# Two Fourier layers on one core: the second pass's modes by channel group in memory, and transfers of 17 or 33 partitions split

## The chip, the cores and the metric

The kernel runs on one core of a Trainium2 chip. The metric is the device time of one execution in microseconds (us); lower is better. All numbers of the trace come from one profiled execution.

## The reference

Two layers are applied to eight images of 256 x 256 points with 64 channels, in 32-bit floats. Both normalize their input over groups of two channels (`_gn`) and add their result to it.

```python
# layer 0: low modes (16 x 16 at the top and at the bottom), a 64 x 64 residual product, silu
res = X @ W_res + b_res
X_ft = jnp.fft.rfft2(Xc, s=(r, r), norm='ortho')
top = jnp.einsum('bixy,ioxy->boxy', X_ft[:, :, :modes, :modes], w0)
bot = jnp.einsum('bixy,ioxy->boxy', X_ft[:, :, r - modes:, :modes], w1)
Xo = jnp.fft.irfft2(out_ft, s=(r, r), norm='ortho')
return jax.nn.silu(Xo + res)
# layer 1: 32 x 17 modes, nothing else
Yf = Yf.at[:, :M0F, :M1].set(jnp.einsum('xyij,bxyj->bxyi', kernel[:M0F, :M1], Xf[:, :M0F, :M1]))
Yf = Yf.at[:, -M0B:, :M1].set(jnp.einsum('xyij,bxyj->bxyi', kernel[-M0B:, :M1], Xf[:, -M0B:, :M1]))
return jnp.fft.irfftn(Yf, axes=(-3, -2), s=(s1, s2), norm='forward')
# together
x = x + _L0_conv_ref(_gn(x), ...)
x = x + _L1_conv_ref(_gn(x), ...)
```

## The kernel before

The transforms are matrix products with tables of sines and cosines, so only the low modes are ever computed. The work is done in five stages, one after the other.

**First pass** (`forward0`). The images are read in 128 chunks of 1 MB (16 a sample). TensorE (PE) makes the modes of layer 0 from them, and the other engines sum squares for the normalization.

**First mixing** (`mix_modes`). For each of 16 columns of modes, TensorE multiplies by the weights, and SP and ACT store the result into the scratch `y0` in memory, in pieces of four rows of modes. `y0` is ordered as plane (real, imaginary), sample, column, channel group, row, channel of the group: `y0 = scratch("y0", [RI, B, L0.KY, L0.NG, ROWS, L0.CG])`. There are four channel groups of 16 channels, and 33 rows.

**Second pass** (`pixels0`). It goes over the 128 chunks again, in 16 halves of samples of 8 chunks each (`UNIT`), and makes layer 0's output. For a half, the inverse transform along one axis (`Inverse.tensor`, L663, tile `b_pg`) turns the modes `b_y` into `b_g`; it is done in four rounds, in the half before. For each of a chunk's four steps TensorE makes the inverse along the other axis (L703) and the residual product from a transposed copy of the image (`b_xt`, L884), ACT applies silu, GpSimd (POOL) adds the image (L951), and SP stores the sum to the scratch `x1`. TensorE then makes layer 1's forward transform along the rows of the new chunk (L857); its 33 rows for each of two column blocks stand in `b_ts`, on partitions 0 to 32 and 64 to 96, and are stored to the scratch `t` (`t_store`, L802). After each half, at its successor's third chunk, SP loads that half of `t` back with the axes exchanged (`u_load`, L809), and TensorE makes the modes of layer 1 from it.

The modes of the next sample are loaded by `Inverse.load` (L642), on SP's queue, at the sixth and the seventh chunk of each sample's first half (`MODES_IN = {5: (0, 1), 6: (2, 3)}`): for each of four channel groups, 32 partitions (two planes of 16 columns), four transfers of 33, 31, 33 and 1 rows, which put together the 98 rows that L703 multiplies. Sample 0's are loaded at the stage's start, half of them by SP and half by ACT.

**Second mixing** and **last pass** (`pixels1`). The modes of layer 1 go to the scratch `y1`. The last pass reads the chunks of `x1` (16 slots, tile `x_x`, L1025), adds the inverse transform (L1078 for one axis into `p_g`, L1105 for the other, L1181 the sum) and stores the output (L1136). Its modes are loaded by `InverseWhole.load` (L1049) with 17 partitions to a transfer (17 columns; two planes, two channel groups): four transfers for sample 0 ahead of the x loads, and four for samples 1 to 7 together behind the ninth x load.

What sets the order is each engine's own list of instructions. SP issues nearly all transfers, in the order in which they stand, and waits in between for semaphores: while one instruction of SP waits or is held, nothing behind it is issued. A chunk's turn on SP in the second pass is: store of x1 (L797), a load of xt (L786), the load of x two chunks ahead (L782, after a wait at L826 for the store that frees the slot), the mode load where there is one, the stores of t, a load of xt.

Of the kernel before, what the change touches and what calls it, by code (L numbers as in the profile page):

```python
# [617 lines left out]
class Inverse:  # L618
# [9 lines left out]
        self.summed, self.hi, self.lo = t.sem("g_summed"), t.sem("g_hi"), t.sem("g_lo")  # L628
        self.tick = t.sem("g_tick")

    LOADS = 4

    def load(self, sp, b, tiles):

        lay = self.lay
        if not is_first(b):
            sp.wait_ge(self.summed, lay.RR * HALF * b)
        for g in tiles:
            src = self.y_dram[:, b, :, g]
            y = self.y[lay.GP * g:lay.GP * g + lay.KYR]  # L640
            for dst, rows in ((0, slice(0, ROWS)), (ROWS, slice(1, 1 + LOW - ROWS)), (LOW, slice(0, ROWS)), (LOW + ROWS, slice(ROWS - 1, ROWS))):
                sp.dma_start(y[:, dst:dst + rows.stop - rows.start], src[:, :, rows]).then_inc(self.loaded, 16)  # L642

    def round(self, b, half, r):
        return self.lay.RR * (HALF * b + half) + r
# [6 lines left out]

    def tensor(self, pe, r, b, half):
        lay = self.lay
        pe.wait_ge(self.loaded, 16 * self.LOADS * lay.NG * (b + 1))
        free = lay.NG * (self.round(b, half, r) + 1) - 4
        if not (isinstance(free, int) and free <= 0):
            pe.wait_ge(self.lo, free)
        settle(pe, self.tick)
        for cc in range(GC):  # L660
            for g in range(lay.NG):
                rows = slice(lay.GP * g, lay.GP * g + lay.KYR)
                mm = self.nc.tensor.matmul(self.bank(r, g)[0:KG, cc * P:(cc + 1) * P], self.y[rows, :, GC * r + cc],  # L663
                                           self.tab[rows, half * P:(half + 1) * P], start=True, stop=True, skip_group_check=True)
        mm.then_inc(self.summed, 1)
# [59 lines left out]
def pixels0(nc, lay, k, x_dram, xt_dram, y_dram, x1_dram, t_dram, u_dram, spectrum, sq):  # L725
# [3 lines left out]
    STEPS = UNIT * SB  # L729
    SUB = 4  # L730
    TSLOTS, LAG = 8, 2
    MODES_IN = {5: (0, 1), 6: (2, 3)}
    with Tiles(nc, "b") as t:
        x = t.sb("x", [P, SLOTS, J, WC * C])
        sl = t.sb("sl", [P, SB, BANK])
# [42 lines left out]
        with nc.Block() as block:  # L778
            @block.sync
            def _(sp):  # L780
                def load(b, n):
                    sp.dma_start(x[:, n % SLOTS], x_dram[b, n]).then_inc(loaded[n % SLOTS], 16)  # L782

                def xt_load(b, n, a):
                    m = BLK * n + a
                    sp.dma_start(xt[:, m % TSLOTS], xt_dram[b, n, :, a]).then_inc(xt_loaded[m % TSLOTS], 16)  # L786

                def xt_next(b, n, a):

                    v, m = divmod(BLK * (PER * b + n) + a + TSLOTS, BLK * PER)  # L790
                    if v < B:
                        sp.wait_ge(pixels, J * (BLK * (PER * b + n) + a + 1))
                        xt_load(v, m // BLK, m % BLK)

                def x1_store(b, n):
                    sp.wait_ge(added, 2 * (PER * b + n + 1))
                    sp.dma_start(x1_dram[b, n], x[:, n % SLOTS].rearrange("p j w -> p (j w)")).then_inc(x1_stored[n % SLOTS], 16)  # L797

                def t_store(b, n):
                    sp.wait_ge(t_copied, PER * b + n + 1)  # L800
                    for a in range(BLK):
                        sp.dma_start(t_dram[b][:, BLK * n + a], ts[RP * a:RP * a + ROWS, n % 2]).then_inc(t_stored[n % 2], 16)  # L802

                def u_load(b, w):
                    sp.wait_ge(t_stored[0], 16 * (PER * b + UNIT * (w + 1)))
                    sp.wait_ge(t_stored[1], 16 * (PER * b + UNIT * (w + 1)))
                    if w == 0 and not is_first(b):
                        sp.wait_ge(modes, 2 * b)
                    sp.dma_start(u[:, w], u_dram[b, w]).then_inc(u_loaded, 16)  # L809

                def body(b, half, after, new):
                    first = is_first(b)
                    for s in range(UNIT):
                        n = UNIT * half + s
                        before = (b, n - 1) if n else (b - 1, PER - 1)
                        if s == 2 and not (first and half == 0):
                            u_load(b if half else b - 1, 1 - half)
                        if not (first and n == 0):
                            x1_store(*before)
                        xt_next(b, n, 0)  # L820
                        v, ahead = divmod(PER * b + n + SLOTS - LAG, PER)
                        if v < B and not (first and n < LAG):
                            used = PER * b + n - LAG
                            sp.wait_ge(summed, used + 1)
                            sp.wait_ge(squared, 2 * (used + 1))
                            sp.wait_ge(x1_stored[used % SLOTS], 16 * (used // SLOTS) + 16)  # L826
                            load(v, ahead)
                        if s in MODES_IN and new is not None:
                            G.load(sp, new, MODES_IN[s])
                        if not (first and n == 0):  # L830
                            t_store(*before)
                        xt_next(b, n, 1)

                G.load(sp, 0, range(0, lay.NG, 2))
                for m in range(TSLOTS):
                    xt_load(0, m // BLK, m % BLK)
                    if m % BLK:
                        load(0, m // BLK)
                units_in_line(sp, body)
                x1_store(B - 1, PER - 1)  # L840
                t_store(B - 1, PER - 1)
                u_load(B - 1, 1)
                for s in range(SLOTS):
                    sp.wait_ge(x1_stored[s], 16 * (NCH // SLOTS))
# [55 lines left out]

            @block.scalar
            def _(act):
                G.load(act, 0, range(1, lay.NG, 2))
                G.first_scalar(act)

                def square(b, half, s, a):
# [6 lines left out]
                def t_copy(b, half, s):  # L913
                    n = chunk(b, half, s)
                    act.wait_ge(summed, n + 1)
                    if not (isinstance(n, int) and n < 2):
                        act.wait_ge(t_stored[s % 2], 16 * PER * b + 16 * UNIT * half + 32 * (s // 2))
                    nc.scalar.activation(ts[:, s % 2], tp[:], ACT.Copy).then_inc(t_copied, 1)

                def later(b, half, i, first):  # L920
# [107 lines left out]
class InverseWhole:  # L1028
# [15 lines left out]
    def load(self, eng, samples, loaded):  # L1044
        lay = self.lay
        for g in range(lay.NG):
            for i in range(RI):
                first = lay.GP * g + lay.KY * i
                eng.dma_start(self.y[first:first + lay.KY, samples].rearrange("p b r c -> p b (r c)"),  # L1049
                              self.y_dram[i, samples, :, g].rearrange("b y r c -> y b (r c)")).then_inc(loaded, 16)  # L1050

    def round(self, b, half, r):
        return self.RR * (HALF * b + half) + r
# [7 lines left out]
    def tensor(self, pe, r, b, half):  # L1061
        lay = self.lay
        if is_first(b):
            pe.wait_ge(self.cleared, 1)
            pe.wait_ge(self.loaded[0], 16 * RI * lay.NG)
        else:
            pe.wait_ge(self.loaded[1], 16 * RI * lay.NG)
        free = lay.NG * (self.round(b, half, r) + 1) - 4
        if not (isinstance(free, int) and free <= 0):
            pe.wait_ge(self.copied, free)  # L1070
# [129 lines left out]
def build(nc, d, out):  # L1200
# [2 lines left out]
        return nc.dram_tensor(name, shape, F32, kind="Internal").ap()  # L1203

    t1 = scratch("t1", [B, ROWS, W, C])
    y0 = scratch("y0", [RI, B, L0.KY, L0.NG, ROWS, L0.CG])
    y1 = scratch("y1", [RI, B, L1.KY, L1.NG, ROWS, L1.CG])
    x1 = scratch("x1", [B, PER, P, J, WC * C])
    by_row = lambda a: a.rearrange("i b y g r c -> (i b) y g r c")

    with Tiles(nc, "k") as t:
        k = {"ident": t.sb("ident", [P, P]), "rows_h": t.sb("rows_h", [P, J * RP]), "inv_h": t.sb("inv_h", [KG, H], F32R),
# [7 lines left out]
        with Tiles(nc, "w0") as tw:  # L1220
            spectrum, sq = tw.sb("spectrum", [P, B, L0.S]), tw.sb("sq", [P, B, C])
            arena = tw.sb("arena", [P, Weights0.PARTS, KN * L0.KYR * C // Weights0.PARTS])
            x = arena[:, 3].rearrange("p (s j w) -> p s j w", s=SLOTS, j=J)
            x_loaded = tw.sems("x_loaded", SLOTS)
            wt = Weights0(nc, tw, arena, d["w0"])
            forward0(nc, d, L0, k, arena, x, x_loaded, d["x"], spectrum, sq, wt)
            mix_modes(nc, L0, "m0", k, sq, spectrum, by_row(y0), wt)
        with Tiles(nc, "x1") as tx:
            with Tiles(nc, "s1") as ts:
                spectrum, sq = ts.sb("spectrum", [P, B, L1.S]), ts.sb("sq", [P, B, C])  # L1230
                pixels0(nc, L0, k, d["x"], d["xt"], y0, x1, t1.rearrange("b r (v w) c -> b r v (w c)", w=WB),
                        t1.rearrange("b r (v p) c -> b v p r c", p=P), spectrum, sq)
                mix_modes(nc, L1, "m1", k, sq, spectrum, by_row(y1), Weights1(nc, d["w1"]))
            pixels1(nc, L1, k, Stream(tx, x1), 0, y1, out)


# [24 lines left out]
```

## Time and profile before

| | us |
|---|---|
| median of 3 runs (2630.93 to 2642.23) | 2632.01 |
| the profiled execution's own time | 2631.27 |
| its span, first to last instruction | 2629.5 |
| TensorE (PE) busy | 2181.4 (83%) |
| VectorE (DVE) busy | 1442.6 (55%) |
| ScalarE (ACT) busy | 1132.5 (43%) |
| GpSimd (POOL) busy | 900.1 (34%) |
| moved by DMA | 892.41 MB, 339 GB/s over the span |

SP stands for SyncE; its instructions are issues of transfers and waits and are not counted as busy. The busy share is an average over five stages. The DMA share of a stretch is the mean over 16 DMA engines of the time that their packets took, so it can come out a little over 1. A time in brackets behind an instruction is how long its engine was idle before it, and what ended that. In rows of SP's queue the time of a group of issues runs from its first to the end of its last. Tiles carry the letter of their stage: `b_` the second pass, `p_` the last pass, `m_` a mixing.

### The profile page before, as it was taken

To read this page: it belongs to the slowest core of one execution; us is meant where nothing else is said; L and a number is where in the kernel's file an instruction comes from. 1 tells how busy PE (TensorE), PEld (TensorE's weight loads), DVE (VectorE), ACT (ScalarE), POOL (GpSimd) and SP (SyncE) were. 2 spreads that over 40 slices of the span, in tenths; PEclk is the share of its full clock that TensorE was granted. 3 is DMA by queue.
4 is the path that set the end of the run, shared out by engine and by line. 5 is a ranking of instruction groups with operands and counts; after the bars stand their busy time and mean duration, and the time that the engine had idled before them with its cause. 6 is when DMAs were issued, how large, how long until landed. Compare 5 with 4: busy or idle time off the path is not lost. (4 is left out here: it accounts for less than half of the span.)

```text
span 2629.5 us, 55250 instructions
## 1 busy us (share of the span) xinstructions
PE 2181.4 (83%) x22630; PEld 1421.2 (54%) x22630; DVE 1442.6 (55%) x1213; ACT 1132.5 (43%) x1697; POOL 900.1 (34%) x388
## 2 busy tenths in 40 slices
PE   5999997368998988899898989985372999999994
PEld 1565566356676766767676666764231444433341
DVE  5887785345655656465564656653231544454442
ACT  6787683145645556465564646551110111101110
POOL 5786682025544445455454545560000000000000
PEclk8999997578999999999899999995555555555555
DMA  9998896268989989899898989995725999999998
GB/s 391 347 359 322 303 357 248 70 227 340 384 316 365 392 294 397 337 370 362 329 389 316 400 323 375 389 392 184 238 96 202 405 425 426 426 426 426 425 426 377
DMA packets 186200, 892.41 MB, mean 339 GB/s; under 512 B 34198, under 2 KB 57528, under 8 KB 101336
## 3 DMA queue, kind: packets, MB, share of 16 engines
q1 hardware_dynamic: 177288, 886.13, 85.9%
q8 instruction: 197, 3.23, 0.5%
q10 hardware_dynamic: 8656, 2.57, 0.4%
q14 instruction: 59, 0.48, 0.0%
HBM read 598.41 MB, written 290.20 MB: 338 GB/s over the span
## 5 line engine op out<-in xcount | busy, mean ns | idle before, releaser
L951 POOL TENSOR_TENSOR b_x<-b_x,b_sl 128x1024 f32<-128x1024 f32 x256 | 603.2, 2367 | 763.6 <-DMA b_x<-in_x 429.2
L970 DVE TENSOR_REDUCE b_part<-b_q 128x64 f32<-128x1024 f32 x256 | 499.3, 1961 | 151.0 <-ACT b_q L911 146.7
L884 PEld LDWEIGHTS b_z<-k_wscaled,b_xt 128*128 128x128 f32 x4096 | 566.7, 200 | 23.3
L884 PE MATMUL b_z<-k_wscaled,b_xt 128*128 (+1 forms) x4096 | 567.5, 284 | 0.0
L1105 PE MATMUL p_z<-p_g,k_inv_h 33*128 33x512 f32 x1024 | 475.0, 1090 | 96.3 <-DVE x_x L1181 94.9
L1181 DVE TENSOR_TENSOR x_x<-x_x,p_z 128x1024 f32<-128x1024 f32 x256 | 308.2, 1220 | 400.5 <-DMA x_x<-x 206.4
L934 ACT ACTIVATE b_sl<-b_z 128x512 f32<-128x512 f32 x512 | 303.2, 595 | 429.2 <-PE b_z L884 378.3
L680 DVE SCALAR_TENSOR_TENSOR b_g<-b_g,k_signs,b_pg 34x512 fp32r<-34x512 f32 x256 | 188.9, 751 | 342.2 <-ACT b_g L675 339.3
L703 PE MATMUL b_z<-b_g,k_inv_h 98*128 98x512 f32 x512 | 258.8, 505 | 103.5 <-ACT b_sl L934 81.3
L1105 PEld LDWEIGHTS p_z<-p_g,k_inv_h 33*128 33x128 f32 x1024 | 146.2, 314 | 339.4 <-DVE x_x L1181 222.0
L1086 ACT ACTIVATE p_g<-p_pg 128x512 f32<-128x512 f32 x128 | 76.0, 597 | 581.9 <-PE p_pg L1078 499.1
L333 POOL TENSOR_TENSOR a_red<-a_red,a_q 128x1024 f32<-128x1024 f32 x120 | 288.4, 2403 | 46.6 <-ACT a_q L295 37.7
L243 PE MATMUL a_tp<-w_arena,k_rows_h 128*64 128x512 f32 x1024 | 261.1, 616 | 25.3 <-DMA w_arena<-in_x 25.3
L355 DVE TENSOR_REDUCE a_red<-a_q 128x64 f32<-128x1024 f32 x128 | 261.8, 2051 | 30.5 <-ACT a_q L295 29.3
L295 ACT ACTIVATE a_q<-w_arena 128x2048 f32<-128x2048 f32 x128 | 247.5, 1934 | 69.7 <-DVE a_red L355 48.1
L857 PE MATMUL b_tp<-b_x,k_rows_h 128*64 128x512 f32 x1024 | 266.6, 644 | 7.7 <-POOL b_x L951 7.7
L911 ACT ACTIVATE b_q<-b_x 128x1024 f32<-128x1024 f32 x256 | 269.8, 1054 | 1.6 <-POOL b_x L951 1.0
L703 PEld LDWEIGHTS b_z<-b_g,k_inv_h 98*128 98x128 f32 x512 | 100.1, 195 | 210.1 <-ACT b_sl L934 98.6
L1078 PEld LDWEIGHTS p_pg<-k_inv_w,p_y 34*33 34x33 f32 x4096 | 109.5, 172 | 117.6 <-issue 117.6
L675 ACT ACTIVATE b_g<-b_pg 64x512 fp32r<-64x512 f32 x256 | 148.8, 586 | 42.3 <-PE b_pg L663 42.3
L243 PEld LDWEIGHTS a_tp<-w_arena,k_rows_h 128*64 128x64 f32 x1024 | 87.0, 139 | 112.8 <-issue 62.9
L1078 PE MATMUL p_pg<-k_inv_w,p_y 34*33 34x64 f32 x4096 | 124.2, 310 | 26.9 <-DMA p_y<-y 25.1
(72 smaller groups left out, 1347.0 us busy)
## 6 DMA issues: line engine op xcount, KB each, us to landing
w_arena<-in_x SPq DMA_DIRECT2D x128, 1024.0 KB, 6.2
b_xt<-in_xt SPq DMA_DIRECT2D x256, 512.0 KB, 12.1
b_x<-in_x SPq DMA_DIRECT2D x128, 1024.0 KB, 11.8
x<-b_x SPq DMA_DIRECT2D x128, 1024.0 KB, 14.0
x_x<-x SPq DMA_DIRECT2D x128, 1024.0 KB, 22.1
out<-x_x SPq DMA_DIRECT2D x128, 1024.0 KB, 24.1
m_w<-in_w SPq DMA_DIRECT2D x17, 1024.0 KB, 6.3
t<-b_ts SPq DMA_DIRECT2D x256, 66.0 KB
```

The source lines that it names most:

```text
L243: mm = nc.tensor.matmul(tp[RP * a:RP * (a + 1), s % 2], k["rows_h"][:, j * RP:(j + 1) * RP], x[:, s % SLOTS, j, a * BANK:(a + 1) * BANK], ...
L333: nc.gpsimd.tensor_tensor(total, total, q[:, s % 2, 1], ALU.add).then_inc(pooled, 1)
L355: nc.vector.tensor_reduce(red[:, s], q[:, s % 2, 0].rearrange("p (w c) -> p c w", c=C), AX.X, ALU.add).then_inc(reduced, 1)
L703: return self.nc.tensor.matmul(z, self.k["inv_h"][:, j * P:(j + 1) * P], self.g[0:KG, half, w:w + WB], start=True, stop=True, skip_group_c ...
L857: mm = nc.tensor.matmul(tp[RP * a:RP * (a + 1)], k["rows_h"][:, j * RP:(j + 1) * RP], x[:, s % SLOTS, j, cols(a)], start=(j == 0), stop=(j ...
L884: mm = nc.tensor.matmul(z[:, i % 2, c * P:(c + 1) * P], xt[:, m % TSLOTS, j, c * P:(c + 1) * P], k["wscaled"][:, b], start=False, stop=Tru ...
L911: nc.scalar.activation(q[:, a], x[:, s % SLOTS, :, cols(a)], ACT.Square).then_inc(squared, 1)
L934: nc.scalar.activation(sl[:, i % SB], z[:, i % 2], ACT.Silu).then_inc(silu, 1)
L951: nc.gpsimd.tensor_tensor(here, here, sl[:, J * a:J * (a + 1)], ALU.add).then_inc(added, 1)
L970: nc.vector.tensor_reduce(part[:, BLK * (s % SUB) + a], q[:, a].rearrange("p j (w c) -> p c (j w)", c=C), AX.X, ALU.add).then_inc(reduced, 1)
L1105: mm = self.nc.tensor.matmul(z[:, a], self.k["inv_h1"][rows, j * P:(j + 1) * P], self.g[rows, half, WB * n:WB * (n + 1)], start=True, stop ...
L1181: nc.vector.tensor_tensor(here, here, z[:, j].rearrange("p a n -> p (a n)"), ALU.add).then_inc(added, 1)
```

## The change

The scratch `y0` gets the channel group as its outermost dimension, so that the 128 partitions of a sample's modes (group, plane, column) are reached by one pattern. `Inverse.load` then issues four transfers of 128 partitions for a sample, where it issued sixteen of 32, all of them at the sixth chunk; the pieces for the rows are as before but for their order. For sample 0 SP issues two of them and ACT two. `t_store` stores 32 of the 33 rows of each column block in one transfer each, and the last row of both blocks in a third, of two partitions. `InverseWhole.load` splits each transfer of 17 partitions into one of 16 and one of 1. The counts that the engines wait for follow the number of transfers.

```diff
@@ Inverse
-    LOADS = 4
-
-    def load(self, sp, b, tiles):
-
-        lay = self.lay
+    PIECES = ((0, slice(0, ROWS)), (LOW, slice(0, ROWS)), (ROWS, slice(1, 1 + LOW - ROWS)), (LOW + ROWS, slice(ROWS - 1, ROWS)))
+    LOADS = len(PIECES)
+
+    def load(self, eng, b, pieces=slice(0, 4)):
+
         if not is_first(b):
-            sp.wait_ge(self.summed, lay.RR * HALF * b)
-        for g in tiles:
-            src = self.y_dram[:, b, :, g]
-            y = self.y[lay.GP * g:lay.GP * g + lay.KYR]
-            for dst, rows in ((0, slice(0, ROWS)), (ROWS, slice(1, 1 + LOW - ROWS)), (LOW, slice(0, ROWS)), (LOW + ROWS, slice(ROWS - 1, ROWS))):
-                sp.dma_start(y[:, dst:dst + rows.stop - rows.start], src[:, :, rows]).then_inc(self.loaded, 16)
+            eng.wait_ge(self.summed, self.lay.RR * HALF * b)
+        src = self.y_dram[:, :, b].rearrange("g i y r c -> (g i) y r c")
+        for dst, rows in self.PIECES[pieces]:
+            eng.dma_start(self.y[:, dst:dst + rows.stop - rows.start].rearrange("p r c -> p (r c)"),
+                          src[:, :, rows].rearrange("q y r c -> q y (r c)")).then_inc(self.loaded, 16)
...
-        pe.wait_ge(self.loaded, 16 * self.LOADS * lay.NG * (b + 1))
+        pe.wait_ge(self.loaded, 16 * self.LOADS * (b + 1))
@@ pixels0
-    MODES_IN = {5: (0, 1), 6: (2, 3)}
+    STORES = 16 * (BLK + 1)
+    MODES_IN = 5
...
                     for a in range(BLK):
-                        sp.dma_start(t_dram[b][:, BLK * n + a], ts[RP * a:RP * a + ROWS, n % 2]).then_inc(t_stored[n % 2], 16)
+                        sp.dma_start(t_dram[b][0:ROWS - 1, BLK * n + a], ts[RP * a:RP * a + ROWS - 1, n % 2]).then_inc(t_stored[n % 2], 16)
+                    sp.dma_start(t_dram[b][ROWS - 1, BLK * n:BLK * (n + 1)], ts[ROWS - 1:P:RP, n % 2]).then_inc(t_stored[n % 2], 16)
...
-                        if s in MODES_IN and new is not None:
-                            G.load(sp, new, MODES_IN[s])
+                        if s == MODES_IN and new is not None:
+                            G.load(sp, new)
...
-                G.load(sp, 0, range(0, lay.NG, 2))
+                G.load(sp, 0, slice(0, 2))
...
-                G.load(act, 0, range(1, lay.NG, 2))
+                G.load(act, 0, slice(2, 4))
@@ InverseWhole
-                eng.dma_start(self.y[first:first + lay.KY, samples].rearrange("p b r c -> p b (r c)"),
-                              self.y_dram[i, samples, :, g].rearrange("b y r c -> y b (r c)")).then_inc(loaded, 16)
+                for ky in (slice(0, lay.KY - 1), slice(lay.KY - 1, lay.KY)):
+                    eng.dma_start(self.y[first + ky.start:first + ky.stop, samples].rearrange("p b r c -> p b (r c)"),
+                                  self.y_dram[i, samples, ky, g].rearrange("b y r c -> y b (r c)")).then_inc(loaded, 16)
@@ build
-    y0 = scratch("y0", [RI, B, L0.KY, L0.NG, ROWS, L0.CG])
+    y0 = scratch("y0", [L0.NG, RI, B, L0.KY, ROWS, L0.CG])
...
-            mix_modes(nc, L0, "m0", k, sq, spectrum, by_row(y0), wt)
+            mix_modes(nc, L0, "m0", k, sq, spectrum, y0.rearrange("g i b y r c -> (i b) y g r c"), wt)
```

## Rows read from the trace of the kernel before

**Rows 1.** The profile's page: GB/s that the DMA engines moved, in 40 slices.
```profile
GB/s 391 347 359 322 303 357 248 70 227 340 384 316 365 392 294 397 337 370 362 329 389 316 400 323 375 389 392 184 238 96 202 405 425 426 426 426 426 425 426 377
```

**Rows 2.** Busy time by stretch, in us from the span's start.
```profile
core 0: us, PE busy (x) PEld busy (x) DVE busy (x) ACT busy (x) POOL busy (x), PEclk, DMA share, GB/s
1000.00:1036.00 36.00, 35.48 (x291) 26.32 (x287) 27.48 (x23) 26.08 (x44) 19.97 (x10) 1.00 1.02 420
...
2200.00:2400.00 200.00, 190.21 (x1674) 82.62 (x1672) 98.66 (x82) 25.08 (x42) 0.00 (x0) 0.50 1.01 426
```

**Rows 3.** The chain that ended last: start us, us, what.
```profile
1911.21 26.64 SPq L1049
...
1937.90 19.00 SPq L1049
...
1956.94 19.00 SPq L1049
...
1975.98 18.97 SPq L1025
```

**Rows 4.** Busy time by stretch, from the last pass's first load to the end.
```profile
1892.00:1919.00 27.00, 6.39 (x229) 6.18 (x233) 1.22 (x1) 3.26 (x6) 0.00 (x0) 0.50 0.95 347
1919.00:1995.00 76.00, 44.63 (x375) 18.93 (x367) 21.98 (x18) 5.86 (x10) 0.00 (x0) 0.50 0.07 28
1995.00:2017.00 22.00, 0.00 (x0) 0.00 (x0) 0.00 (x0) 0.00 (x0) 0.00 (x0) 0.50 0.98 355
2017.00:2629.50 612.50, 539.86 (x4528) 230.60 (x4528) 286.26 (x238) 66.87 (x112) 0.00 (x0) 0.50 0.98 412
```

**Rows 5.** Timeline of PE and DVE in the last pass's start.
```profile
1910.88 5.55 PE L1078 MATMUL p_pg<-k_inv_w,p_y 34*33 34x64 f32 x196 [25.15 <-DMA p_y<-y]
...
1921.27 2.08 PE L1105 MATMUL p_z<-p_g,k_inv_h 33*128 33x512 f32 x4 [1.18 <-ACT p_g L1086]
...
2021.35 2.35 DVE L1181 TENSOR_TENSOR x_x<-x_x,p_z 128x1024 f32<-128x1024 f32 x2 [58.69 <-DMA x_x<-x]
```

**Rows 6.** DMA issues of the whole span: count, KB each, median us to landing.
```profile
t<-b_ts SPq DMA_DIRECT2D x256, 66.0 KB
...
b_y<-y SPq DMA_DIRECT2D x60, 66.0 KB
...
p_y<-y SPq DMA_DIRECT2D x4, 490.9 KB
...
y<-m_yh SPq DMA_DIRECT2D x33, 4.0 KB, 3.4
```

**Rows 7.** Timeline of SP's queue: the mode loads of one sample.
```profile
1069.37 11.91 SPq L642 DMA_DIRECT2D b_y<-y  x8
...
1085.11 11.86 SPq L642 DMA_DIRECT2D b_y<-y  x8
```

**Rows 8.** Busy time by stretch in the second pass, between loads of u.
```profile
721.78:809.23 87.45, 76.51 (x706) 60.39 (x705) 43.13 (x33) 43.03 (x68) 37.83 (x17) 0.92 0.88 335
...
1121.89:1192.49 70.60, 64.82 (x515) 48.31 (x514) 49.17 (x41) 46.50 (x77) 37.66 (x17) 0.95 0.96 374
1505.23:1590.77 85.54, 73.52 (x719) 57.81 (x718) 44.56 (x33) 44.17 (x71) 37.74 (x17) 0.94 0.90 345
1660.43:1730.51 70.08, 67.36 (x659) 53.13 (x658) 41.38 (x30) 41.10 (x64) 37.83 (x17) 0.98 1.00 391
...
1079.00:1083.00 4.00, 4.00 (x76) 3.75 (x73) 0.00 (x0) 1.08 (x2) 0.66 (x1) 1.00 0.31 114
```

**Rows 9.** Timelines of SP's queue and PE at the second pass's start.
```profile
509.25 6.38 SPq L642 DMA_DIRECT2D b_y<-y  x8
...
535.14 2.04 PE L663 MATMUL b_pg<-k_inv_w,b_y 32*98 32x128 f32 x32 [33.50 <-DMA b_y<-y]
...
557.41 0.79 PE L703 MATMUL b_z<-b_g,k_inv_h 98*128 98x512 f32 x1 [3.49 <-DVE b_g L680]
```

**Rows 10.** What SP's queue waited for, 700 to 1780 us: total, times, longest.
```profile
SPq L826 <- DMA x<-b_x: 340.3, 70, 6.9
```

More of the change, by code:

```diff
@@ L801, in t_store @@
                     for a in range(BLK):
-                        sp.dma_start(t_dram[b][:, BLK * n + a], ts[RP * a:RP * a + ROWS, n % 2]).then_inc(t_stored[n % 2], 16)
+                        sp.dma_start(t_dram[b][0:ROWS - 1, BLK * n + a], ts[RP * a:RP * a + ROWS - 1, n % 2]).then_inc(t_stored[n % 2], 16)
+                    sp.dma_start(t_dram[b][ROWS - 1, BLK * n:BLK * (n + 1)], ts[ROWS - 1:P:RP, n % 2]).then_inc(t_stored[n % 2], 16)
                 def u_load(b, w):
-                    sp.wait_ge(t_stored[0], 16 * (PER * b + UNIT * (w + 1)))
-                    sp.wait_ge(t_stored[1], 16 * (PER * b + UNIT * (w + 1)))
+                    sp.wait_ge(t_stored[0], STORES * (PER * b + UNIT * (w + 1)) // 2)
+                    sp.wait_ge(t_stored[1], STORES * (PER * b + UNIT * (w + 1)) // 2)
                     if w == 0 and not is_first(b):
@@ L916, in t_copy @@
                     if not (isinstance(n, int) and n < 2):
-                        act.wait_ge(t_stored[s % 2], 16 * PER * b + 16 * UNIT * half + 32 * (s // 2))
+                        act.wait_ge(t_stored[s % 2], STORES // 2 * PER * b + STORES // 2 * UNIT * half + STORES * (s // 2))
                     nc.scalar.activation(ts[:, s % 2], tp[:], ACT.Copy).then_inc(t_copied, 1)
@@ L1064, in tensor @@
             pe.wait_ge(self.cleared, 1)
-            pe.wait_ge(self.loaded[0], 16 * RI * lay.NG)
+            pe.wait_ge(self.loaded[0], 16 * 2 * RI * lay.NG)
         else:
-            pe.wait_ge(self.loaded[1], 16 * RI * lay.NG)
+            pe.wait_ge(self.loaded[1], 16 * 2 * RI * lay.NG)
         free = lay.NG * (self.round(b, half, r) + 1) - 4
@@ L1205, in build @@
     t1 = scratch("t1", [B, ROWS, W, C])
-    y0 = scratch("y0", [RI, B, L0.KY, L0.NG, ROWS, L0.CG])
+    y0 = scratch("y0", [L0.NG, RI, B, L0.KY, ROWS, L0.CG])
     y1 = scratch("y1", [RI, B, L1.KY, L1.NG, ROWS, L1.CG])
     x1 = scratch("x1", [B, PER, P, J, WC * C])
-    by_row = lambda a: a.rearrange("i b y g r c -> (i b) y g r c")
     with Tiles(nc, "k") as t:
@@ L1232, in build @@
                         t1.rearrange("b r (v p) c -> b v p r c", p=P), spectrum, sq)
-                mix_modes(nc, L1, "m1", k, sq, spectrum, by_row(y1), Weights1(nc, d["w1"]))
+                mix_modes(nc, L1, "m1", k, sq, spectrum, y1.rearrange("i b y g r c -> (i b) y g r c"), Weights1(nc, d["w1"]))
             pixels1(nc, L1, k, Stream(tx, x1), 0, y1, out)
```

## The prediction

> **What bounds the kernel now.** I read the page first, and of it the line of GB/s [rows 1]. The kernel has four parts: a first pass over the image, a mixing of modes, the second pass (slices 8 to 27, about 509 to 1780 us), a second mixing, and the last pass from 1892 us. In the last pass the line stands at 425 to 426, but its beginning has two slices of 238 and 96; in the second pass it swings between about 290 and 400. Two stretches without holes say what the ceiling is [rows 2]: 426 GB/s in the last pass with a DMA share of 1.01, 420 GB/s in the second pass with 1.02, where PE is busy 98.6% of the time as well. So DMA sets the pace of both passes, in the second with PE close behind, and time is lost wherever the 16 engines are not all fed. One engine's share of the ceiling is 426 / 16 = 26.6 GB/s.
>
> Then I looked for the holes. The chain that ended last goes through SP's queue at L1049, the last pass's mode load: pieces of 26.64, 19.00, 19.00 and 18.97 us, the last of them an x load that waits behind the fourth [rows 3]. These are the four transfers of 17 partitions by seven samples, 490.9 KB each [rows 6]. 502.7 kB in 19.00 us are 26.5 GB/s, just one engine's share, and the stretch 1919 to 1995 agrees: 28 GB/s, DMA share 0.07, about 1/16 [rows 4]. One engine works for 76 us, the other 15 wait because SP's queue is in order, and the x loads and stores behind it cannot be issued.
>
> The second pass has the same kind of hole in each sample. SP is held for 11.91 and 11.86 us by the two halves of a mode load, eight transfers each [rows 7], and behind them DMA falls to 114 GB/s [rows 8]. The price is read from stretches between two loads of u, eight chunks each. The six that hold a mode load take 85.5 to 87.5 us (the first and the last are shown); the others about 70.6; and the same half of the last sample, for which no mode load follows, 70.08 [rows 8]. So one mode load costs about 16 us, and there are seven (the seventh lies ahead of the first load of u). The eighth, for sample 0, stands at the head: issued at 509.25, and PE starts on it only at 535.14, after 33.50 us of idling for it [rows 9].
>
> **The change part by part.** *Last pass, mode loads.* From 1892 to 2017 us the rows give 27 x 347 + 76 x 28 + 22 x 355 = 19.3 MB in 125 us [rows 4]: 16 x loads and the modes. With 16 of the 17 partitions spread, nothing is left that must run on one engine except rests of one partition, 29.6 kB each, 1.1 us on one engine. At 420 GB/s the 19.3 MB take 46 us, at the 347 to 355 of the same rows 55. The four added issues of each load cost SP a few us at most. What hides the rest: PE gets its first modes soon after 1894 instead of 1910.88, needs 10.4 us to its first output product [rows 5], and has some six chunks ready when the x loads end near 1939, so stores follow at once. DVE's wait of 58.69 us for x [rows 5] goes. From there on the 612.5 us to the end [rows 4] stay, since they are DMA at its ceiling. I take 125 - 47 = 78 us, bounds 66 (the lower rate, and a later PE) and 84.
>
> *Second pass, mode loads.* Sixteen transfers become four of 128 partitions, 803 kB in all (98 rows of 16 channels of 4 bytes on 128 partitions), at one place of SP's queue instead of two. On all 16 engines that is 1.9 us. A stretch with a mode load should come down to the 70.08 us of the last sample's, plus one round of spectral products more on PE (2.04 us at half clock [rows 9]), plus the transfer: 72 to 75, I take 74. Six stretches averaging 86.3 us and a seventh like them give 7 x 12.3 = 86 us. Bounds: 50, if the new lump still opens a hole of 5 us, and 105, if x loads that now come earlier fill it altogether. PE, busy 67.36 of the 70.08 us, is late next; it forbids more. The wait on earlier sums ahead of the load is the same; what stands behind it on SP's queue (the stores of t and the next load of xt) moves up.
>
> The count of engines for the new load is shown by no row; the nearest rows are the old load (SP held 24 us in all) and the x loads, and a load of 128 partitions is like the latter. The Trainium skill, page "DMA: Bandwidth & Descriptors", section "Why a DMA increments its semaphore by 16 and not by 1", says that a transfer uses the largest count up to 16 that divides the slowest dimension of both sides; by that the last pass's 17 partitions run on one engine, and the trace agrees (0.07 of 16). By that rule the new load, whose source begins with a dimension of 8, would run on 8 engines, 3.8 us instead of 1.9, and the sum would be up to 13 us smaller.
>
> *Head of the second pass.* 25.9 us lie between the issue and PE's start [rows 9]. Two issues on each of SP and ACT, 1.9 us of transfer and a landing of some us leave 7 to 8: 18 us less, bounds 5 and 20. The first x and xt loads move up with it, from behind the eight issues that took SP 6.38 us, so they don't become the wait.
>
> *Stores of t.* Two of 33 partitions [rows 6] become two of 32 and one of two partitions. 135 kB a chunk are 0.32 us if spread evenly. The clean stretch shows how much unevenness there can be: 420 against 426 GB/s is 1.4%, 0.11 us of a chunk of 8 us, 14 us over 128 chunks. Against it stand 128 more issues, near 0.4 us each, 55 us of SP; they lie in SP's own waits for the x store to land, 340.3 us [rows 10]; without that cover they would cost the 55. I take a gain of 6, bounds -10 and 20.
>
> *Layout in memory.* The first mixing writes the same number of pieces, only to other places; I take zero, since those stores lie behind PE and SP there, bounds -5 and 5. The added waits' counts follow the number of transfers and wait for nothing new.
>
> Sum: 78 + 86 + 18 + 6 = 188 us. The profiled execution took 2631.27 us (span 2629.5), 0.7 below the runs' median of 2632.01: 2631 - 188 = 2443 us.
>
> **The rivals.** *A: the new mode load is still confined to few engines* (its 803 kB on two would be 15.1 us, as a lump). Then head and middle gain nothing, and only 78 and 6 are left: 2547 us. For it speaks that the old load, of 32 partitions, was slow though 32 is an even count; against it the x loads of 128 partitions. Chance 0.06.
>
> *B: PE holds the second pass.* It is busy 98.6% in the clean stretch [rows 2]. If stretches with a mode load stay at 82 us, by products that pile up after the load of u, the middle gives 30 instead of 86: 2499 us. Against it speaks 70.08 with nearly the same work. Chance 0.06.
>
> *C: the last pass's split does not spread*, because the 16 partitions by seven samples still go out on one engine. Then 78 goes: 2521 us. Against it: nothing in the rows but that the old transfer of 17 ran at one engine's share. Chance 0.04.
>
> *D, slower: the small rests.* Each of the 128 stores of two partitions must land before its buffer is free and before u is read. The nearest row, 4.0 KB, lands 3.4 us after issue [rows 6]; 128 of them in series would be 435 us, and the kernel would take 2631 + 435 - 182 = 2884 us. It decides from 182 / 128 = 1.4 us of each that reaches the path. Against it: the buffer of t is double, and the large stores wait in the same queue for longer. The skill's same page, section "Rules for kernel authors", advises to coalesce small transfers, since under 64 KB one pays mostly overhead. Chance 0.02. That nothing measurable happens, because other waits take all of it, has 0.02.
>
> **How the numbers follow.** The forecast has a chance of 0.80, the rivals the rest. The predicted time is the forecast's, 2443 us. Its own bounds added up are 2631 - 66 - 50 - 5 + 15 = 2525 and 2631 - 84 - 105 - 20 - 25 = 2397; not all fall to one side, so I take 2412 to 2510, which holds B too and leaves out A, C and D. Within 0.5% (13 us, about what a measurement of this kernel can tell from no change) stays 0.02, slower 0.02, faster 0.96.
>
> **What would show it.** In the profile after: no piece of SP's queue at L1049 over some us in the chain, and no stretch under 200 GB/s after the last pass's first load; the last pass some 660 us from first load to end. In the second pass SP held by the mode load for under 6 us once a sample, 72 to 76 us between loads of u in every half; PE's first spectral products about 8 us after the mode load's issue. The prediction is wrong if DMA still falls below half its rate behind the mode load (A), if the stretches stay over 80 us with PE busy (B), if a hole of tens of us stays at L1049 (C), or if loads of u wait longer for the stores of t (D).

## The result, and the profile after

The changed kernel took 2469.61 us (median of 4 runs, 2458.21 to 2479.67) where the kernel before took 2633.22 beside it: a ratio of 0.937, 95% interval 0.932 to 0.942. Faster was forecast, with 2443 us in a range of 2412 to 2510. The profiled execution took 2458.21 us, span 2456.4, so it is compared with the 2631.27 us and the span of 2629.5 of before.

The page after, GB/s in 40 slices of 61.4 us, answers to [rows 1]. The first pass is as it was; from slice 10 on the second pass stands at 370 to 400, where it swung, and the slices with 238 and 96 are gone from the beginning of the last pass.

```profile
GB/s 394 346 357 307 357 312 351 87 165 346 383 395 375 397 400 386 384 384 392 372 398 395 387 387 385 391 390 226 258 247 425 425 426 427 425 425 426 425 426 349
```

In the last pass, two rows of SP's queue before, and then SP's queue and TensorE (PE) after, as timelines (start us, us, engine, line, count; answering to [rows 3, 5]):

```profile
1890.95 1.20 SPq L1049 DMA_DIRECT2D p_y<-y  x4
...
2010.99 12.44 SPq L1136 DMA_DIRECT2D out<-x_x  x5
```

```profile
1790.04 2.65 SPq L1051 DMA_DIRECT2D p_y<-y  x8
1792.73 4.70 SPq L1026 DMA_DIRECT2D x_x<-x  x9
1797.47 7.89 SPq L1051 DMA_DIRECT2D p_y<-y  x8
1805.40 16.81 SPq L1026 DMA_DIRECT2D x_x<-x  x7
1822.26 20.39 SPq L1138 DMA_DIRECT2D out<-x_x  x5
```
```profile
1794.19 5.56 PE L1080 MATMUL p_pg<-k_inv_w,p_y 34*33 34x64 f32 x196 [9.40 <-DMA p_y<-y]
...
1805.15 2.08 PE L1107 MATMUL p_z<-p_g,k_inv_h 33*128 33x512 f32 x4 [1.17 <-ACT p_g L1088]
```

The second mode load holds SP for 7.89 us; before, the fourth transfer alone left the x load behind it waiting 18.97. PE has its first modes 4.2 us after the first issue (20 before), and the first store is issued 32 us after it instead of 120. The chain that ended last now shows a different head: from 1794 to 1926 us it runs through PE (L1107 and L1080), and from 1927 on through the output's stores as before.

```profile
1898.28 27.70 PE p_z L1107 x64
1926.00 1.00 DVE x_x L1183
1927.00 24.61 DMA out<-x_x
```

But busy time by stretch shows that the hole has not gone:

```profile
1792.00:1816.00 24.00, 18.34 (x400) 12.99 (x402) 3.97 (x4) 6.13 (x11) 0.00 (x0) 0.50 0.95 387
...
1836.00:2456.40 620.40, 552.12 (x4558) 234.38 (x4556) 293.31 (x245) 66.89 (x112) 0.00 (x0) 0.50 0.99 418
```
```profile
1817.00:1835.00 18.00, 18.00 (x162) 7.88 (x160) 9.71 (x9) 2.73 (x5) 0.00 (x0) 0.50 1.03 128
```

From 1817 to 1835 us DMA moves 128 GB/s at a share of 1.03: here all 16 engines are busy, and slow. That is another thing than the 28 GB/s at 0.07 of [rows 4], where one engine was busy and 15 were idle. 18 us at 128 GB/s are 2.3 MB, about the second mode load. From 1836 on DMA is at 418 GB/s with a share of 0.99, so what the hole costs DMA is not made up later, though the chain runs through PE until 1926.

In the second pass, SP's mode load of one sample and the stretches to the next two loads of u (answering to [rows 7, 8]):

```profile
876.45 3.60 SPq L640 DMA_DIRECT2D b_y<-y  x4
```
```profile
774.34:842.93 68.59, 64.70 (x526) 48.03 (x523) 50.83 (x42) 48.65 (x81) 37.98 (x17) 1.00 0.99 391
842.93:917.78 74.85, 69.53 (x690) 55.90 (x690) 40.78 (x30) 40.30 (x64) 37.59 (x16) 0.95 1.00 386
```

SP is held 3.60 us instead of 23.8, and a stretch with a mode load takes 74.85 us instead of 85.5 to 87.5. And at the head (answering to [rows 9]) PE starts 11.2 us after the issue, where it took 25.9:

```profile
511.27 1.29 SPq L640 DMA_DIRECT2D b_y<-y  x2
```
```profile
522.52 2.04 PE L662 MATMUL b_pg<-k_inv_w,b_y 32*98 32x128 f32 x32 [18.69 <-DMA b_y<-y]
...
544.80 0.79 PE L702 MATMUL b_z<-b_g,k_inv_h 98*128 98x512 f32 x1 [3.49 <-DVE b_g L679]
```

Each stage's time is the distance between instructions of the trace: the first mode load's issue, the first product of L702, the loads of u, the first issue of the last pass's modes, the end. In us:

| stretch | before | changed | less |
|---|---|---|---|
| up to the first mode load's issue | 509.2 | 511.3 | -2.0 |
| from there to the first product (head) | 48.2 | 33.5 | 14.6 |
| from there to the first load of u (holds a mode load) | 94.8 | 85.5 | 9.3 |
| six stretches with a mode load | 517.8 | 447.5 | 70.3 |
| seven stretches without, up to the last sample | 490.4 | 483.2 | 7.3 |
| the last two, to the last load of u | 123.6 | 122.9 | 0.7 |
| last load of u to the last pass (second mixing) | 106.9 | 106.2 | 0.7 |
| last pass | 738.6 | 666.4 | 72.2 |
| span | 2629.5 | 2456.4 | 173.1 |

### The profile page after: what moved, and what is told of

Its sections match the earlier page's. It is cut to its first block and busy times, and to the rows that moved or that the text cites. A ratio compares the mean times of both kernels' runs of the same rounds, so it can differ in the third digit from the quotient of the medians.

```text
span 2456.4 us, 55290 instructions
## 1 busy us (share of the span) xinstructions
PE 2148.3 (87%) x22630; PEld 1400.5 (57%) x22630; DVE 1442.6 (59%) x1213; ACT 1133.6 (46%) x1697; POOL 901.8 (37%) x388
## 5 line engine op out<-in xcount | busy, mean ns | idle before, releaser
L885 PEld LDWEIGHTS b_z<-k_wscaled,b_xt 128*128 128x128 f32 x4096 | 553.1, 196 | 22.5
L885 PE MATMUL b_z<-k_wscaled,b_xt 128*128 (+1 forms) x4096 | 554.6, 279 | 0.0
L1107 PE MATMUL p_z<-p_g,k_inv_h 33*128 33x512 f32 x1024 | 474.6, 1090 | 39.7 <-DVE x_x L1183 38.5
L1107 PEld LDWEIGHTS p_z<-p_g,k_inv_h 33*128 33x128 f32 x1024 | 146.1, 314 | 282.6 <-DVE x_x L1183 169.0
L702 PE MATMUL b_z<-b_g,k_inv_h 98*128 98x512 f32 x512 | 254.1, 496 | 50.3 <-ACT b_sl L935 29.5
L858 PE MATMUL b_tp<-b_x,k_rows_h 128*64 128x512 f32 x1024 | 253.6, 617 | 10.4 <-POOL b_x L952 10.3
L702 PEld LDWEIGHTS b_z<-b_g,k_inv_h 98*128 98x128 f32 x512 | 98.6, 193 | 152.9 <-issue 81.1
L1080 PEld LDWEIGHTS p_pg<-k_inv_w,p_y 34*33 34x33 f32 x4096 | 109.5, 172 | 102.4 <-issue 102.4
L674 ACT ACTIVATE b_g<-b_pg 64x512 fp32r<-64x512 f32 x256 | 148.3, 584 | 27.7 <-PE b_pg L662 27.7
L662 PE MATMUL b_pg<-k_inv_w,b_y 32*98 32x128 f32 x2048 | 106.2, 346 | 33.0 <-DMA b_y<-y 18.7
## 6 DMA issues: line engine op xcount, KB each, us to landing
b_xt<-in_xt SPq DMA_DIRECT2D x256, 512.0 KB, 11.6
w_arena<-in_w SPq DMA_DIRECT2D x4, 4096.0 KB, 14.6
```

Source lines behind the costliest of these rows:

```text
L702: return self.nc.tensor.matmul(z, self.k["inv_h"][:, j * P:(j + 1) * P], self.g[0:KG, half, w:w + WB], start=True, stop=True, skip_group_c ...
L858: mm = nc.tensor.matmul(tp[RP * a:RP * (a + 1)], k["rows_h"][:, j * RP:(j + 1) * RP], x[:, s % SLOTS, j, cols(a)], start=(j == 0), stop=(j ...
L885: mm = nc.tensor.matmul(z[:, i % 2, c * P:(c + 1) * P], xt[:, m % TSLOTS, j, c * P:(c + 1) * P], k["wscaled"][:, b], start=False, stop=Tru ...
L1107: mm = self.nc.tensor.matmul(z[:, a], self.k["inv_h1"][rows, j * P:(j + 1) * P], self.g[rows, half, WB * n:WB * (n + 1)], start=True, stop ...
```

## The experiments

The theory after the result: the gains come from putting transfers on more engines, in three places that do not touch; what is missing against the forecast went into mode loads that run on enough engines but slowly, because their engines write into few neighbouring partitions at a time. The rivals: that the parts only work together; that the small transfers cost; that TensorE is what holds the second pass now; that SP's order and not the single engine was the price.

**The changed kernel again, and its parts alone.** Four kernels on one chip. The first is the changed kernel unedited; each of the others is the kernel before with one part of the diff.

> The changed kernel once more, as a second profile of it: 2455 to 2480 us, as its first runs had it. Theory: the spread of 20 us lies in the second pass, where DMA and TensorE are both near their limits, so its stretches between loads of u differ from the first profile (74.5 and 69 us) while the last pass stays within 2 us of 666. Rival: the spread lies in the last pass, in the hole behind its second mode load.

> The kernel before with the last pass's split alone. Theory: the three parts of the change work in different stages and add up, so this alone gives the 72 us that the last pass got shorter in the changed kernel: 2561 us, range 2553 to 2570; the second pass is as before (86 us for a stretch with a mode load). Rival: part of the 72 us comes from y0's other layout or from the clock, then under 60 us come off (over 2573).

> The kernel before with y0's layout and the four loads of 128 partitions alone; t and the last pass as before. Theory: head (about 14 us) and seven stretches (about 11.5 us each) give 94 us: 2538 us, range 2525 to 2550, stretches with a mode load at 75 us. Rival: without the split stores of t the engines stay uneven and the stretch falls only to 80: then 2575 us.

> The kernel before with the split of the stores of t alone. Theory: 0.1 us less a chunk where DMA sets the pace, so the stretches without a mode load fall from 70.1 to 69 us and the whole by 5 to 12 us: 2624 us. Rival (the small rests cost, as in the prediction's slower case): no change or slower, over 2633 us.

| kernel | median us | ratio, 95% interval | head | stretch with mode load | without | last pass |
|---|---|---|---|---|---|---|
| before | 2632.86 | | 48.2 | 86.3 | 70.1 | 738.6 |
| changed, again | 2455.14 | 0.933 (0.930 to 0.935) | 33.8 | 74.0 | 68.9 | 666.0 |
| last pass alone | 2559.11 | 0.973 (0.970 to 0.975) | 48.0 | 86.2 | 70.2 | 665.8 |
| modes alone | 2543.03 | 0.967 (0.964 to 0.970) | 33.0 | 75.6 | 70.1 | 738.6 |
| t alone | 2624.65 | 0.997 (0.995 to 0.998) | 47.8 | 85.7 | 69.3 | 736.8 |

The columns of stretches are means over six and over seven; those of before are from its own trace. 74, 90 and 8 us come off, 172 in all, and 178 for the whole change on the same chip. So the parts add up, and each sits where it was looked for: the last pass's split is 72.7 us off the last pass and leaves the head and the stretches as they were, the modes are the head and the stretches, the stores of t are about 1 us of each stretch without a mode load and 0.6 of one with it. The rivals to the parts fell: 2559 is not over 2573, 2543 not 2575, 2625 not 2633.

The expectation on the spread failed in part. Three profiles of the changed kernel (the third is below) have spans of 2456.4, 2448.3 and 2466.3 us and last passes of 666.4, 666.0 and 666.6, so the rival is out; but the second mixing takes 106.2, 104.1 and 111.3, about 7 of the 18 us between the last two, and only the rest is the second pass. Why the second mixing differs from run to run was not tried.

**Neighbouring partitions.** Three versions of the changed kernel and, for comparison, the changed kernel itself, on one chip. In the first, the last pass's transfers of 16 partitions take every second partition:

```diff
-        inv[:, :lay.KYR] = np.concatenate([m * np.cos(pw), -m * np.sin(pw)], 0)
+        both = np.stack([m * np.cos(pw), -m * np.sin(pw)], 0)
+        inv[:, :lay.KYR] = (both.transpose(1, 0, 2) if n else both).reshape(lay.KYR, W)
...
-                first = lay.GP * g + lay.KY * i
+                first = lay.GP * g + i
...
-                    eng.dma_start(self.y[first + ky.start:first + ky.stop, samples]
+                    eng.dma_start(self.y[first + RI * ky.start:first + RI * (ky.stop - 1) + 1:RI, samples]
```

> The changed kernel, with the two planes of the last pass's modes interleaved on the partitions (real and imaginary of one column side by side, the table's rows likewise), so that a transfer's 16 partitions are every second one of 32. Same bytes, same piece size, same engines, same source. Theory (the hole behind the second mode load comes from 16 engines writing into 16 neighbouring partitions at a time): DMA moves about 220 to 250 GB/s there instead of 115 to 145, the hole is half as long, and the last pass takes 657 us instead of 666; the whole 9 us less than the changed kernel. Rival (the reading side or the piece size sets that rate): the same 115 to 145 GB/s, 666 us.

In the second, the second pass's 128 partitions come from sixteen blocks of memory:

```diff
-        src = self.y_dram[:, :, b].rearrange("g i y r c -> (g i) y r c")
+        src = self.y_dram[:, :, :, b].rearrange("g h i y r c -> (g h i) y r c")
...
-    y0 = scratch("y0", [L0.NG, RI, B, L0.KY, ROWS, L0.CG])
+    y0 = scratch("y0", [L0.NG, 2, RI, B, L0.KY // 2, ROWS, L0.CG])
```

> The changed kernel, with y0 ordered so that the 128 partitions of a sample are sixteen blocks of eight partitions in memory instead of eight blocks of sixteen (each plane's columns in two halves, the table's rows likewise). Theory (the mode load ran on 8 engines, and in pairs on the same few partitions' port): 16 engines, half the time; SP held under 2.5 us instead of 2.9 to 4.9, stretches with a mode load 72.5 us instead of 74.2, PE's start about 9.5 us after the first mode load's issue instead of 11.5; the whole 12 to 16 us less than the changed kernel. Rival (TensorE holds these stretches by now): they stay within 0.7 us of 74.2, and only the head gains.

> Both of these changes on the changed kernel. If they add up as the theory says: 21 to 25 us less than the changed kernel, near 2432 us; by the rivals of both, within 5 us of it.

> The changed kernel a third time, on the chip of the three kernels beside it, to compare them with: 2450 to 2475 us, last pass 666 us, stretches with a mode load 74.2 us.

| kernel | median us | ratio, 95% interval | head | stretch with mode load | last pass |
|---|---|---|---|---|---|
| changed, third | 2468.13 | 0.934 (0.932 to 0.937) | 33.9 | 74.8 | 666.6 |
| every second partition | 2460.21 | 0.932 (0.930 to 0.934) | 33.2 | 74.8 | 660.8 |
| sixteen blocks | 2449.13 | 0.928 (0.925 to 0.931) | 28.2 | 74.3 | 666.1 |
| both | 2446.74 | 0.927 (0.925 to 0.930) | 27.7 | 74.8 | 660.5 |

With every second partition, the same bytes from the same places in the same pieces go at 190 GB/s instead of 128, again with all engines busy. Busy time by stretch, of that kernel:

```profile
1827.00:1839.00 12.00, 12.00 (x148) 6.20 (x148) 5.61 (x5) 2.39 (x4) 0.00 (x0) 0.50 1.04 190
```

So the rate hangs on which partitions are written, and the rival (reading side, piece size) fell. Why neighbours are slower no run shows. The last pass is 5.8 us shorter, not 9: the rate rose by half and did not double, and issuing eight transfers with a step took SP 4.10 us where it took 2.65, so that the x loads start later. The whole is 8 us under the changed kernel beside it, but the intervals of the two ratios overlap; the reading rests on the rate and on the last pass, which differed by only 0.6 us between three profiles of the changed kernel. SP's queue in that kernel:

```profile
1797.13 4.10 SPq L1052 DMA_DIRECT2D p_y<-y  x8
1801.28 4.52 SPq L1027 DMA_DIRECT2D x_x<-x  x9
1805.85 8.06 SPq L1052 DMA_DIRECT2D p_y<-y  x8
```

With sixteen blocks PE starts 5.9 us after the first issue instead of 11.6 in the changed kernel beside it, more than was expected; the theory holds for the head. Its timelines of SP and PE:

```profile
510.61 1.23 SPq L643 DMA_DIRECT2D b_y<-y  x2
```
```profile
516.49 2.04 PE L665 MATMUL b_pg<-k_inv_w,b_y 32*98 32x128 f32 x32 [12.90 <-DMA b_y<-y]
```

But the stretches stay at 74.3 us, within the rival's 0.7 of the changed kernel, and SP is held for 2.89 to 3.88 us where it was held for 3.17 to 4.97, and not for under 2.5. There a faster mode load gains nothing that can be seen. The whole is 19 us under the changed kernel on its chip, more than the 12 to 16 expected, but only 6 of these are the head's: of the 24 us between the two profiles, 6 lie in the second mixing and 4 in the last two stretches, which differ between profiles of the changed kernel as well. The version with both is 21 us under the changed kernel, and the intervals of the ratios do not meet; 6 us of that are the head's and 6 the last pass's, and the other 9 are put down to nothing. The total lies in the range that the theory gave, but by luck: what it expected of the stretches did not come.

**Engines or number of transfers.** The kernel before with its old layout, each mode transfer of the second pass split in its two planes:

```diff
-                sp.dma_start(y[:, dst:dst + rows.stop - rows.start], src[:, :, rows]).then_inc(self.loaded, 16)
+                for i in range(RI):
+                    at = y[lay.KY * i:lay.KY * (i + 1), dst:dst + rows.stop - rows.start]
+                    sp.dma_start(at, src[i, :, rows]).then_inc(self.loaded, 16)
```

> The kernel before, y0's layout unchanged, with each of the second pass's 16 mode transfers split in two of 16 partitions (one plane each): 32 transfers a sample, twice as many. Theory (what cost 16 us a sample was that a transfer ran on few of the 16 engines, not the number of transfers): with 16 partitions it runs on 16 engines, though all into 16 neighbouring partitions; stretches with a mode load fall from 86 us to 76 to 79, and the whole takes 2560 to 2590 us. Rival (the number of issues, or the small pieces, cost it): 32 issues hold SP longer, stretches of 88 us or more, the whole 2640 us or more.

2569.35 us, ratio 0.977 (0.973 to 0.982), stretches of 78.8 us in the mean, PE's start 9.0 us after the issue:

```profile
510.82 7.28 SPq L644 DMA_DIRECT2D b_y<-y  x16
```
```profile
519.83 2.04 PE L665 MATMUL b_pg<-k_inv_w,b_y 32*98 32x128 f32 x32 [16.05 <-DMA b_y<-y]
```

Twice as many transfers of half the size are 63 us faster than before. What was dear was not their number but that a transfer whose source begins with two planes was carried by few engines. The record of the single pieces in the traces says how few. Of the pieces of 2112 bytes (33 rows of one column) that SP's transfers move at the head, the kernel before has two or fewer under way at once for all but 0.1 us; one plane to a transfer has up to 14, the changed kernel eight or more for most of the time and at most 10, sixteen blocks up to 20. That fits 2, 16, 8 and 16 engines, with transfers that follow one another overlapping a little. 78.8 is 4 us above the changed kernel's stretches. In one load the issues of the two halves hold SP for 9.14 and 9.78 us, where the changed kernel's four hold it for some 4; that this makes the 4 us is not shown.

**Small rests.** The rest of t by two transfers of one partition:

```diff
-                    sp.dma_start(t_dram[b][ROWS - 1, BLK * n:BLK * (n + 1)], ts[ROWS - 1:P:RP, n % 2]).then_inc(t_stored[n % 2], 16)
+                        last = RP * a + ROWS - 1
+                        sp.dma_start(t_dram[b][ROWS - 1:ROWS, BLK * n + a], ts[last:last + 1, n % 2]).then_inc(t_stored[n % 2], 16)
```

> The changed kernel with the rest of t stored by two transfers of one partition instead of one of two: 128 more small transfers. Theory (their issue lies in waits that SP has anyway): within 6 us of the changed kernel, the ratio to the kernel before 0.932 to 0.938; stretches without a mode load 69 us. Rival (each small transfer costs on the path): at 0.4 us each 51 us more, a ratio near 0.954, and stretches of 8 chunks 3 us longer.

2451.18 us, ratio 0.931 (0.928 to 0.933), stretches without a mode load of 68.7 us. The changed kernel's ratios were 0.933 to 0.937. Another 128 small transfers cost nothing that can be seen.

**What the mode load still costs.** No mode loads after sample 0, so that all samples use its modes:

```diff
-                        if s == MODES_IN and new is not None:
-                            G.load(sp, new)
...
-        pe.wait_ge(self.loaded, 16 * self.LOADS * (b + 1))
+        pe.wait_ge(self.loaded, 16 * self.LOADS)
```

> The changed kernel without the second pass's mode loads after sample 0; all samples use sample 0's modes, so that part of the computation is left out. Theory (TensorE's work and the load of u hold these stretches now, not the mode load): 72.5 to 73.5 us for a stretch that had the load, where the changed kernel takes 74.3, and 7 to 12 us less in all. Rival (the mode load, on engines that share a port, is still the price): 70 us, and over 25 us less in all.

2433.25 us, ratio 0.927 (0.921 to 0.932). The stretches that had the load take 71.6 to 74.5 us, 72.4 in the mean, the others 67.7, and the first one 80.2 instead of 85.5. Two of these stretches, busy time:

```profile
689.11:760.71 71.60, 66.50 (x675) 53.11 (x674) 40.04 (x29) 38.24 (x61) 37.56 (x16) 0.98 1.00 394
760.71:827.52 66.81, 66.45 (x542) 49.90 (x541) 51.68 (x43) 50.63 (x85) 38.16 (x17) 1.00 1.00 395
```

The truth lies between the two theories. By the length of a stretch it is nearer to TensorE's: without any mode load the second stretch has PE busy 66.45 of 66.81 us. The first has PE busy 66.50 of 71.60 us, so PE's work is a floor there and not the whole; of the 5.1 us without PE the load of u ends 1.5, and 3.1 end with nothing that the profile shows. DMA's share is 1.00 in both, so TensorE is not alone in holding them. The two longer waits of PE:

```profile
701.12 1.19 PE L148 MATMUL b_sx<-k_cols_w,b_u 128*64 128x34 f32 x28 [1.53 <-DMA b_u<-t]
...
742.52 0.79 PE L702 MATMUL b_z<-b_g,k_inv_h 98*128 98x512 f32 x1 [3.11 <-issue]
```

Against the first profile of the changed kernel, the mode load still costs 2.2 us in its own stretch and 1.3 in the next, by the means, and 5 in the first. By the whole it costs more than TensorE's theory had (7 to 12 us) and less than the rival's 25: 18 us against the kernel with two rests, on the same chip.

**SP's order.** The kernel before, its last pass's second mode load issued by ACT:

```diff
-                    if n == UNIT:
-                        G.load(sp, slice(1, B), G.loaded[1])
...
             def _(act):
+                G.load(act, slice(1, B), G.loaded[1])
                 G.first_scalar(act)
```

> The kernel before with the last pass's second mode load (four transfers of 17 partitions, unsplit) issued by ACT at the start of the pass instead of by SP behind the ninth x load. Theory (one engine must carry 2 MB and a sixteenth of all else, so the queue in which they stand does not matter): the last pass still takes 725 to 745 us (738 before). Rival (the loss came from SP's queue being in order): the x loads and stores go on beside it, and the pass takes 665 to 700 us.

2624.41 us, ratio 0.998 (0.996 to 1.000), last pass 732.1 us. That is in the theory's range, but the run does not decide: ACT itself was held by the issue for 104 us, and its copies, for which TensorE waits, came after that. Its timeline:

```profile
1888.35 104.02 ACTq L1049 DMA_DIRECT2D p_y<-y  x4
1992.42 2.07 ACT L1086 ACTIVATE p_g<-p_pg 128x512 f32<-128x512 f32 x4 [107.71 <-issue]
```

With SP's queue free of the load, all 16 x loads were issued by 1949 us, and still nothing was stored before 2006:

```profile
1890.15 58.63 SPq L1025 DMA_DIRECT2D x_x<-x  x16
2005.86 20.51 SPq L1136 DMA_DIRECT2D out<-x_x  x5
```

Whether the stores could have gone on beside the single engine, and with it what SP's order alone was worth, stays open.

## Why the prediction was right, point by point

**The bound.** Right. DMA at its ceiling sets the last pass (425 to 427 GB/s in nine slices after, 425 to 426 in seven before), and DMA and PE together the second pass: in the stretch of 74.85 us DMA's share is 1.00 and PE is busy 69.53 us.

**The last pass.** The mechanism was right, the term of 78 us measured 72. What was mis-sized is the 47 us for the first 19.3 MB. They were worked out as if 16 engines were the full rate. Measured, 24 us at 387 GB/s, 18 at 128 and the microsecond between them make 12.0 MB by 1835 us; the other 7.3 MB at 425 take 17 more, 60 us in all from 1792. What was left took 604.4 us to the end, 8 less than the 612.5 of before, which the prediction had called DMA at its ceiling. They were not: the first 23 of them moved 221 GB/s, as busy time by stretch of the kernel before shows, and at 426 they would have been 12. In the changed kernel no such stretch follows. The first issue lies 2.0 us ahead of 1792, where before it lay 1.1 ahead of 1892, so 125 - 60 + 8 - 1 = 72. The stretch of before:

```profile
2017.00:2040.00 23.00, 17.37 (x160) 7.94 (x160) 10.34 (x9) 2.39 (x4) 0.00 (x0) 0.50 0.56 221
```

The lower bound of 66 covered it, though it was reasoned from a lower rate of x loads and a later PE. The slow stretch itself was shown to hang on the partitions written. The Trainium skill, page "SBUF — State Buffer", section "Door 1: The DMA port swizzle", says that DMA reaches the partitions through 16 ports, four neighbouring partitions to one, and that a transfer's bandwidth is the number of ports it touches times 27.2 GB/s. By that the 16 neighbours from partition 0 on have 4 ports, 109 GB/s, and every second of 32 has 8, 218 GB/s; those from partition 17 on have 5, by an estimate 136 GB/s. The runs have 128, some of it other transfers at the edges, and 190. So the two agree in kind and nearly in size; by an estimate from that page the second mode load's 2.0 MB would have stood at some 17 us in the sum instead of 5, and the forecast for this part at 66 us.

**The second pass's mode loads.** 86 us forecast, 79.6 measured: six stretches fell by 11.7 us (12.3 forecast), the seventh by 9.3. Not all of it is the mode loads': with the modes alone the same stretches gained 64.2 and 9.4, 73.6 in all, and the stores of t alone took 3.9 off the six. The stretch came to 74.6 us, with 74 taken. Of the uncertainty over engines, the prediction chose all 16 by the likeness to x loads. The experiment with sixteen blocks and the count of pieces fit eight: the head's wait halved when the source had sixteen blocks. With eight the prediction would have taken 13 us off its sum, which makes 175, the total that was measured; that is a coincidence, since the stretches were no shorter with sixteen blocks. Rival B (PE holds the second pass) was true in part: even without a mode load a stretch takes 72.4 us in the mean, with PE busy for 66.50 of the 71.60 us of the one shown; that is well under the 82 that would have cost the gain.

**The head.** 18 us forecast, 14.6 measured, because of the eight engines: the transfer was reckoned at 1.9 us on sixteen and a landing of some us, and with sixteen blocks PE started 5.9 us after the issue, before the 7 to 8 that the prediction had left. The row of that stretch in the changed kernel, which holds the first loads of x and xt as well, shows 195 GB/s:

```profile
512.00:520.00 8.00, 0.00 (x0) 0.00 (x0) 0.00 (x0) 0.00 (x0) 0.00 (x0) 0.50 0.81 195
```

**Stores of t.** 6 forecast, 8 measured, alone and in the whole. That unevenness between engines was the cause is argued from the old 33 partitions and the sizes; no run separates it from other effects of the split. The cover for the added issues was shown: doubling the rests cost nothing.

**Layout in memory.** Zero forecast; the first mixing took 70.9 us before and 70.4 after, from its first product to the first mode load's issue.

**The rivals.** A (few engines still) fell: 74.6 and not 86. C (the last pass does not spread) fell: a DMA share of 1.03 where it was 0.07. D (the rests) fell with the doubled rests. Of the signs that the prediction named, two came out against it: DMA stood at 128 GB/s for 18 us, where no stretch under 200 was to be left after the last pass's first load, and PE's first products came 11.2 us after the issue instead of about 8. SP was held by a mode load for 2.86 to 4.94 us, under the 6 of the prediction.

The four terms were 188 us together and measured 72 + 80 + 15 + 8 = 175, each within its bounds, the stretches counted whole; the second pass began 2 us later than before. The runs' median lies 11 us above the profiled execution, so the gain is 164 us by medians there and 178 on another chip. Where those us sit no trace of those runs shows; between profiled executions it was the second mixing and the second pass that differed.

## What to carry to other kernels

Low GB/s in a short stretch has two meanings, and the DMA share beside it tells them apart: here 28 GB/s at 0.07 was one engine working, and 128 GB/s at 1.03 was all sixteen busy and slow. Look for the first kind before choosing partition counts and layouts: here 17 partitions went out on one engine, and a source that begins with two planes on few. Then look at which partitions a transfer of few partitions writes: spread over all engines, 16 neighbouring ones still moved 128 GB/s and every second one 190. And before paying for a faster load, read off a stretch that has none what the other engines need there.

## What the runs showed of the hardware that was not expected

Transfers of 16 neighbouring partitions ran on all engines at 128 GB/s in all, 30% of the 426 of the last pass, and those of 16 partitions at every second place at 190. ACT was held for 104.02 us by the issue of four transfers that one engine carries, where SP had been held by a single one for 26.64. The second mixing, unchanged, took 103.5 to 111.9 us in fourteen profiles.
